# A 256-step recurrence in column form, with its steps written out and the layer's pieces placed in two gaps of each step

## What was changed

The new vector and its product with the Laplacian are kept as columns: each product is made by matmuls that take 32 columns of the matrix as weights and 32 repeats of the vector as the moving operand, and write to one 32-partition strip of a bank (`deflate`, and the second half of `laplacian`). The row form is still made, for the update of the projector alone; the two matmuls that make it have one column more each, whose sum gives the squared norm. ScalarE copies the row scaled by the reciprocal norm (`vcopy`) and makes the second half's update (`delta`), which GpSimd adds; VectorE adds the first half. `deflate` uses the projector of one step before, and a third group of matmuls that corrects it. The projector has two buffers. The VectorE passes over the identity and ScalarE's Square go away.

The steps are written out in sixteen phases and two trailing ones, not in a loop of two phases. The layer's pieces stand in two gaps of each step (`around`, slot 0 ahead of `laplacian`, slot 1 ahead of `deflate`), and the end of a window's work reaches over up to 26 later steps. Scores of two heads are made together, and the weighted sums of four heads (`attend`); the head's projections have a bank of their own. The residual sum of layer 0 goes from VectorE to GpSimd.

```diff
-        proj = sb("proj", [P, NB, NODES])
-        zc = sb("zc", [P, 2, NB])
-        w = sb("w", [P, NB])
+        STRIDE = P + NB
+        framed = sb("framed", [P, 2, NB * STRIDE])
+        zc = framed[:, :, P:P + NB]
...
-        sq = sb("sq", [P, NODES])
-        ssum = sb("ssum", [P, 1])
+        WIDE = 32
+        lanes = [ps[3], ps[6]]
+        newz = [bank[:, 0:WIDE + 1] for bank in lanes]
+        ROW = NB * (P + 1)
+        rows = [bank[:, P:P + ROW] for bank in lanes]
+        Ax = [bank[:, 388:388 + WIDE + 1] for bank in lanes[::-1]]
+        size = sb("size", [P, 1])
 
 
...
+        def trailing(p, j):
+
+            return [(W, t) for W, t in ((p - 1, j), (p - 2, STEPS + j)) if 0 <= W < WINDOWS]
 
...
+            def project(k, sp_):
+
+                pool.wait_ge(lz_delta, k + 1)
+                pool.tensor_tensor(projs[1 - sp_][:, 1, :], projs[sp_][:, 1, :], delta[:], ALU.add).then_inc(lz_q1, 1)
+
...
+            def maxima(p, j):
+
+                W, u = (p, (j - 1) // 2) if j else (p - 1, 7)
+                if not 0 <= W < WINDOWS:
+                    return
+                v, half = 8 * W + u, 1 - j % 2
+                dve.wait_ge(s_ps, 4 * W + u // 2 + 1)
+                wait_from(dve, p_rdy, v - 1)
+                if half == 0:
+                    highest(u, 0)
+                else:
+                    link(highest(u, 1))
+                    dve.tensor_scalar(nmx[:, u % 2, :], mx[:, u % 2, :], -SCALE, None, ALU.mult).then_inc(m_rdy, 1)
+
+            def recur(p, j):
+                k, sp_ = STEPS * p + j, j % 2
                 zk, rk, vrow = zc[:, sp_, :], scale[:, sp_:sp_ + 1], rows[sp_]
 
                 dve.wait_ge(lz_row, k + 1)
-                dve.wait_ge(lz_kept, k - sp_)
-                if sp_:
-                    dve.wait_ge(s_ps, v + 1)
-                    wait_from(dve, p_rdy, v - 1)
-                for b in range(NB):
-                    dve.tensor_tensor_reduce(junk[:, b * P:(b + 1) * P], vrow[:, b * P:(b + 1) * P], ident[:],
-                                             1.0, 0.0, ALU.mult, ALU.add, zc[:, sp_, b:b + 1]).then_inc(lz_vec, 1)
-                if sp_:
-                    highest(u, 0)
-                if tail_:
-                    tail(*before(i, s), (j, 0))
-                dve.wait_ge(lz_sq, k + 1)
-                inv_ready = D.inc(dve.reciprocal(rinv2[:], ssum[:]))
-                dve.tensor_scalar(rk.bitcast(mybir.dt.int32), ssum[:].bitcast(mybir.dt.int32), -0.5, RSQRT_BITS,
+                wait_from(dve, lz_kept, k - 1)
+                dve.tensor_copy(zk, newz[sp_][:, 0:NB]).then_inc(lz_vec, 1)
+                between(p, j)
+                dve.wait_ge(lz_norm, k + 1)
+                link(dve.tensor_reduce(size[:], vrow[:, P:P + NB], AX.X, ALU.add))
+                dve.reciprocal(rinv2[:], size[:]).then_inc(lz_inv, 1)
+                dve.tensor_scalar(rk.bitcast(mybir.dt.int32), size[:].bitcast(mybir.dt.int32), -0.5, RSQRT_BITS,
                                   ALU.mult, ALU.add).then_inc(lz_scale, 1)
-                dve.wait_ge(D.sem, inv_ready)
-                link(dve.tensor_scalar(w[:], zk, rinv2[:, 0:1], -1.0, ALU.mult, ALU.mult))
-                dve.scalar_tensor_tensor(proj[:, 0, :], vrow, w[:, 0:1], proj[:, 0, :], ALU.mult, ALU.add)
                 dve.wait_ge(lz_Ax, k + 1)
                 dve.wait_ge(lz_scale, k + 1)
-                dve.scalar_tensor_tensor(z[:], ps[5][:, 0:NB * P:P], rk, noise[:, :, bass.ds(k, 1)].rearrange("p b o -> p (b o)"),
+                dve.scalar_tensor_tensor(z[:], Ax[sp_][:, 0:NB], rk, noise[:, :, k:k + 1].rearrange("p b o -> p (b o)"),
                                          ALU.mult, ALU.add).then_inc(lz_z, 1)
-                dve.scalar_tensor_tensor(proj[:, 1, :], vrow, w[:, 1:2], proj[:, 1, :], ALU.mult, ALU.add).then_inc(lz_q, 1)
-                if sp_:
-                    link(highest(u, 1))
-                    dve.tensor_scalar(nmx[:, u % 2, :], mx[:, u % 2, :], -SCALE, None, ALU.mult).then_inc(m_rdy, 1)
-                if tail_:
-                    tail(*before(i, s), (j, 1))
-
...
+            def between(p, j):
+
+                maxima(p, j)
+                for W, t in trailing(p, j):
+                    tail(W, (t, 0))
+
...
-                act.wait_ge(lz_vec, 2 * k + 2)
-                act.wait_ge(lz_scale, k)
-                act.activation(sq[:], rows[sp_], ACT.Square, accum_out=ssum[:]).then_inc(lz_sq, 1)
-                if has_last and sp_:
-                    turned(*last)
-                if head_ and j < 4:
...
+            def turned(W, u):
+
+                act.wait_ge(pT_ps, 8 * W + u + 1)
+                wait_from(act, o_acc, 2 * W + u // 4)
+                act.activation(flat(pT[u % 4]), pT_b[:], ACT.Copy).then_inc(pT_sb[u % 2], 1)
+
...
+                if j == 10 and p + 1 < WINDOWS:
+                    head(p + 1, 0)
+                if p < WINDOWS:
+                    act.wait_ge(lz_norm, k + 1)
+                    act.wait_ge(lz_inv, k + 1)
+                    wait_from(act, lz_q0, k - 1)
+                    act.activation(vcopy[sp_][:, 0:ROW], rows[sp_], ACT.Copy, scale=rinv2[:, 0:1]).then_inc(lz_copy, 1)
+                if weighed:
+                    weigh(W, u, 0)
+                if p < WINDOWS:
+                    act.wait_ge(lz_copy, k + 1)
+                    wait_from(act, lz_q1, k)
+                    act.activation(halves(delta[:]), vhalves[sp_], ACT.Copy, scale=zc[:, sp_, 1:2]).then_inc(lz_delta, 1)
+                if weighed:
+                    weigh(W, u, 1)
...
-            def row(s, k):
-
-                for b, (ready, n) in enumerate(((lz_z, k + 1), (lz_q, k))):
-                    pe.wait_ge(ready, n)
-                    j = pe.matmul(rows[s], z[:, b:b + 1].to_broadcast([P, P]), proj[:, b, :], start=b == 0, stop=b == 1)
+            def deflate(s, k):
+
+                pe.wait_ge(lz_z, k + 1)
+                for h in range(NB):
+                    for b, lz_qb in enumerate((lz_q0, lz_q1)):
+                        if h == 0:
+                            wait_from(pe, lz_qb, k - 1)
+                        for c in range(4):
+                            at = h * P + 32 * c
+                            pe.matmul(newz[s][32 * c:32 * c + 32, h:h + WIDE], projs[1 - s][:, b, at:at + 32],
+                                      z[:, b:b + 1].to_broadcast([P, WIDE]), start=b == 0, stop=False)
+                    if h == 0:
+                        pe.wait_ge(lz_zw, k)
+                        pe.wait_ge(lz_copy, k)
+                    for c in range(4):
+                        j = pe.matmul(newz[s][32 * c:32 * c + 32, h:h + WIDE], vhalves[1 - s][:, h, 32 * c:32 * c + 32],
+                                      zw[:].to_broadcast([P, WIDE]), start=False, stop=True)
                 j.then_inc(lz_row, 1)
 
-            def laplacian(k, sp_):
...
+                pe.wait_ge(lz_z, 1)
                 for h in range(NB):
                     for b in range(NB):
-                        if h == 0:
-                            pe.wait_ge(lz_vec, 2 * k + b + 1)
-                        j = pe.matmul(ps[5][:, h * P:(h + 1) * P], laps[:, b, h * P:(h + 1) * P],
-                                      zc[:, sp_, b:b + 1].to_broadcast([P, P]), start=b == 0, stop=b == 1)
+                        for c in range(4):
+                            at = h * P + 32 * c
+                            j = pe.matmul(newz[0][32 * c:32 * c + 32, h:h + WIDE], projs[0][:, b, at:at + 32],
+                                          z[:, b:b + 1].to_broadcast([P, WIDE]), start=b == 0, stop=b == 1)
...
+            def laplacian(k, sp_):
+
+                pe.wait_ge(lz_vec, k + 1)
+                for b in range(NB):
+                    j = pe.matmul(rows[sp_][:, b * (P + 1):(b + 1) * (P + 1)], zc[:, sp_, b:b + 1].to_broadcast([P, P]),
+                                  framed[:, sp_, b * (P + 1):(b + 1) * (P + 1)], start=True, stop=True)
+                j.then_inc(lz_norm, 1)
+                for h in range(NB):
+                    for b in range(NB):
+                        for c in range(4):
+                            at = h * P + 32 * c
+                            j = pe.matmul(Ax[sp_][32 * c:32 * c + 32, h:h + WIDE], laps[:, b, at:at + 32],
+                                          zc[:, sp_, b:b + 1].to_broadcast([P, WIDE]), start=b == 0, stop=b == 1)
                 j.then_inc(lz_Ax, 1)
 
...
-                v = unit(i, s, u)
-                bb, hd = u // 4, u % 4
-                if u == 0:
-                    pe.wait_ge(k_sb[s], i + 1)
-                wait_from(pe, m_rdy, v - 1)
+                        pe.wait_ge(mean_rdy, 2 * W + 2)
+                for sb_ in range(2):
+                    j = pe.matmul(bank[:, bb * NODES:(bb + 1) * NODES], un[s][:, 2 * bb + sb_, :], adjT[:, sb_, :],
+                                  start=sb_ == 0, stop=sb_ == 1)
+                if bb:
+                    j.then_inc(gps[s], 1)
+
...
```

(200 more changed lines are left out.)

347 lines of the change are left out of this document (131 added, 216 removed).

## The computation

```python
def _L0_gnn_ref(h, W, adj):                      # 4 heads of 32
    qkv = h @ W
    ...
    scores = jnp.einsum('bhid,bhjd->bhij', q, k) / np.sqrt(HEAD_DIM) + mask
    attn = jax.nn.softmax(scores, axis=-1)
    out = jnp.einsum('bhij,bhjd->bhid', attn, v)
...
def _L1_gnn_ref(x, adj, ...):
    h = jax.nn.relu(jnp.einsum('ts,bsh->bth', adj, x @ Wg0 + bg0))
    h = jax.nn.relu(jnp.einsum('ts,bsh->bth', adj, h @ Wg1 + bg1))
    ...                                          # four LSTMs over windows of h
def _L2_gnn_ref(features, A, W1, b1, W2, b2):
    ...
    _, U = jnp.linalg.eigh(L_norm)
    ...
x = _layernorm(x + _L0_gnn_ref(x, L0_gnn_W, adj), axis=-1)
x = _layernorm(x + _L1_gnn_ref(x, adj, ...), axis=-1)
x = _layernorm(x + _L2_gnn_ref(x, adj, ...), axis=-1)
x = _layernorm(x + _L3_gnn_ref(x, adj, L3_gnn_W, L3_gnn_a), axis=-1)
```

## Baseline

| | |
|---|---|
| median of 3 runs | 2670.5 us (2670.32 to 2672.33) |
| the profiled execution's own time | 2673.88 us |
| its span | 2672.1 us, 30861 instructions |
| PE busy | 1754.6 us (66%), 7584 matmul records |
| DVE busy | 1820.8 us (68%) |
| ACT busy | 690.7 us (26%) |
| POOL busy | 144.6 us (5%) |
| mean granted TensorE clock | 0.829 of full speed |

### Profiler output for the unedited kernel

One profiled execution on the slowest core, in us unless ns is written; L12 is line 12 of the kernel. 1 busy time (PEld: TensorE's weight loads), 2 busy tenths in 40 slices (PEclk: granted clock), 3 DMA queues, 4 the chain that ended last, 5 costly groups with the idle time before them and its releaser, 6 DMA issues.

```text
span 2672.1 us, 30861 instructions
## 1 busy us (share of the span) xinstructions
PE 1754.6 (66%) x7584; PEld 1156.0 (43%) x7584; DVE 1820.8 (68%) x7981; ACT 690.7 (26%) x1859; POOL 144.6 (5%) x428
## 2 busy tenths in 40 slices
PE   5999999998989999960253555566763001367665
PEld 3666666666666666640021223332221001256554
DVE  4665656665666666639899777666566887667876
ACT  2333333333333333310042321222211000023222
POOL 1000000000000000000000000000000000011111
PEclk9999999999999999975576877787886555678887
DMA  2000000000000000000000000000000000000000
GB/s 66 1 9 9 8 8 8 8 8 9 8 8 8 8 9 4 1 0 0 0 0 0 0 0 0 0 0 0 0 0 0 0 0 0 0 28 20 31 31 16
DMA packets 30879, 20.93 MB, mean 8 GB/s; under 512 B 1680, under 2 KB 27696, under 8 KB 30768
## 3 DMA queue, kind: packets, MB, share of 16 engines
q1 hardware_dynamic: 30768, 19.88, 2.4%
HBM read 11.49 MB, written 4.19 MB: 6 GB/s over the span
## 4 chain that ended last, share of the span: by engine, by line
PE 49%; DVE 32%; issue 13%; ACT 2%; POOL 2%; SPq 0%; DVEq 0%; DMA 0%; POOLq 0%; ACTq 0%
PE bank L1252 10%; PE bank L1243 9%; PE bank L1453 7%; DVE arena L745 7%; DVE rec L743 5%; PE bank L1319 5%; PE bank L1455 5%; PE bank L1345 4%; DVE arena L783 3%; PE bank L1307 2%; DVE junk L644 2%; DVE rec L780 2%; ACT arena L1174 2%; POOL rstd L387 1%; PE bank L1300 1%
## 5 line engine op out<-in xcount | busy, mean ns | idle before, releaser
L1453 PE MATMUL bank<-arena,wih 128*128 x504 | 339.2, 792 | 280.3 <-DVE arena L829 198.4
L644 DVE CUSTOM_DVE_ANT_0 junk<-bank,ident 128x128 f32<-128x128 f32 x512 | 129.7, 289 | 346.6 <-PE bank L1243 322.7
L1252 PE MATMUL bank<-zc,laps 128*128 128x128 f32 x2048 | 295.0, 286 | 79.1 <-DVE zc L644 79.0
L1252 PEld LDWEIGHTS bank<-zc,laps 128*128 128x128 f32 x2048 | 252.3, 192 | 151.7 <-DVE zc L644 149.6
L1453 PEld LDWEIGHTS bank<-arena,wih 128*128 128x128 f32 x504 | 112.0, 229 | 424.5 <-issue 415.3
L1243 PE MATMUL bank<-proj,z 128*128 128x256 f32 x1028 | 286.7, 402 | 0.8 <-DVE z L659 0.8
L745 DVE SCALAR_TENSOR_TENSOR arena<-rec,cb,arena 128x14 f32<-128x14 f32 x1270 | 239.4, 230 | 22.5
L1174 ACT ACTIVATE arena<-bank,bias 128x512 f32<-128x512 f32 (+1 forms) x252 | 140.8, 636 | 395.9 <-PE bank L1455 319.2
L743 DVE RECIPROCAL rec<-arena 128x28 f32<-128x28 f32 x635 | 207.1, 326 | 17.0
L1243 PEld LDWEIGHTS bank<-proj,z 128*128 128x128 f32 x1028 | 179.7, 192 | 80.2 <-DVE z L659 45.4
L1125 ACT ACTIVATE sq<-bank 128x256 f32<-128x256 f32 x256 | 98.1, 383 | 395.7 <-DVE zc L644 395.2
(11 more groups left out here) (373 smaller groups left out, 2712.3 us busy)
## 6 DMA issues: line engine op xcount, KB each, us to landing
arena<-in_x_dram SPq DMA_DIRECT2D x32, 256.0 KB, 2.9
arena<-arena SPq DMA_DIRECT2D x16, 256.0 KB, 2.4
out_dram<-arena SPq DMA_DIRECT2D x16, 256.0 KB, 2.3
adj_sb<-in_adj_dram SPq DMA_DIRECT2D x1, 256.0 KB, 3.3
w<-in_L_gnn_W_dram SPq DMA_DIRECT2D x1, 192.0 KB, 2.3
w<-in_L_gnn_W_dram SPq DMA_DIRECT2D x3, 64.0 KB, 2.1
wg<-in_L_gnn_Wg_dram SPq DMA_DIRECT2D x2, 64.0 KB, 2.1
bg<-in_L_gnn_bg_dram SPq DMA_DIRECT2D x2, 64.0 KB, 2.7
```

The lines of the kernel that those rows point to most:

```text
L644: dve.tensor_tensor_reduce(junk[:, b * P:(b + 1) * P], vrow[:, b * P:(b + 1) * P], ident[:], 1.0, 0.0, ALU.mult, ALU.add, zc[:, sp_, b:b + ...
L1252: j = pe.matmul(ps[5][:, h * P:(h + 1) * P], laps[:, b, h * P:(h + 1) * P], zc[:, sp_, b:b + 1].to_broadcast([P, P]), start=b == 0, stop=b ...
L1453: j = pe.matmul(dst, wih[:, c, :], window(i, s, p_, nbat, nw, t), start=True, stop=t == 0)
```

## Expected

TensorE's time per step, then the loop of waits, was taken to bound: a 2.7 us loop plus 0.6 us for long pieces makes 3.3 us, saving about 1.05 us over 256 steps, 270 us; predicted 2400 us, between 2270 and 2600.

## Measured

New time over old: 0.8788, so faster.

The kernel after takes 2346.2 us (median of 4 runs, 2345.86 to 2351.67) against 2671.4 us for the kernel before in the same call: a ratio of 0.8788, 95% interval 0.8772 to 0.8803. The profiled execution has a span of 2349.9 us, a mean granted clock of 0.812 and 65686 instructions.

What follows compares the result with a forecast made beforehand.

Steps and rivals of the forecast that it cites:

- long pieces of the layer that overfill their gap: In the recurrence's steps: scores and sums too long for their gap add about 0.6 us a step on average.
- TensorE's time per step is what counts: In the recurrence: TensorE, busy 369 of 400 us, sets the step; once its work falls, the loop of waits counts too.
- Small records at 1.1 us a step: Column products: 80 records take 2.2 us one by one, 0.6 us with four strips side by side; 1.1 us taken.
- About 0.6 us a step back from heads side by side: Layer's sums and scores: handling heads in fours and twos gives back about 0.6 us a step.
- About 3.0 us of TensorE work left: Each recurrence step: some 3.0 us of TensorE work remains after the savings on products and heads.
- A step was forecast at 3.3 us: Recurrence step after the change: the 2.7 us loop plus about 0.6 us for long pieces, 3.3 us.
- the step of before was taken as 4.35 us: Recurrence before the change: 92 steps in 400 us, 4.35 us each, about 1110 us for 256.
- The loop at 2.7 us: Recurrence's waits: small records 1.1 us, row 0.45, z operation 0.21, copy and some four hand-overs 0.9; 2.7 us.
- VectorE does not bind: In the recurrence: VectorE's 245 us busy in 400 falls and does not limit the step.
- The strongest way to end slower: Recurrence: no record overlap with unhidden weight loads, or lower clock; step 4.8 us, 2785 us in all; slower 0.12.
- the later stages stay: Behind the recurrence: the later stages' time does not change; 256 steps save about 270 us.

## Afterwards

### Why the forecast of 2400 us came out 54 us above the measured 2346 us

The forecast had the direction and the mechanism right. Its miss lies mostly in one term, the 0.6 us a step that it added for long pieces of the layer that overfill their gap.

**The main cause.** The kernel went from 2671 to 2346 us since TensorE, the limit before and after, has about 1.3 us less to do or to wait for in each of 256 steps, and the largest part of it exists only because matmuls that write to different 32-partition strips run at the same time. This was shown for the sums and for the products. With the four heads' weighted sums written to one strip, a group of 16 records took 3.51 us in place of 0.95 us and the kernel 2421.7 us. And the same 32 small records of a column product, added to each step, took 0.39 us over four strips and 1.10 us on one. At that price the 80 small records of a step would cost 2.8 us in place of 0.96 us, 1.8 us more, and a step saved only 1.3 us in all; that the column form would then be slower than the row form is worked out, not run.

The Trainium skill says the same in "TensorE: Matmul & The Clock Gate", Part 3: Packing small matmuls, where tiles of the array run concurrently and three column tiles gave 2.38 times the speed. The trace agrees in kind: four column strips gave 3.51 / 0.95 = 3.7 times.

**What made up the gain**, per step of 4.31 us before and 3.03 us after, from the two chains:

- the two products: 0.89 us and 0.88 to 1.07 us before, 1.41 us after, so 0.36 to 0.55 us;
- four heads' sums in 0.95 us in place of 4 x 0.98 us: 5.9 us a window of 16 steps, 0.37 us;
- two heads' scores in 1.06 us in place of 2 x 1.06 us: 4.2 us a window, 0.27 us;
- TensorE's idle time: 31 of 400 us (92 steps) before, 12 of 400 us (133 steps) after, 0.25 us.

They make 1.25 to 1.44 us; measured were 1.27 us. It is a tally from single pieces of the chains and no proof of each share: the transposes, for one, and the 0.27 us that the product of before took longer behind a wait are not in it.

**Each step of the forecast.**

- That TensorE's time per step is what counts was right: it is 97% busy after. With the vector written 64 times in place of 32, TensorE had 0.46 us more to do in a step, and 94 of these 118 us reached the time.
- Small records at 1.1 us a step, between 0.6 us (four strips at once) and 2.2 us (one by one): measured 0.96 us. Both bounds were too low, since the price is not the columns' alone: a record took 0.011 us even with 4 columns, and 0.035 us on one strip, which makes 2.8 us. That 1.1 us came near is in part luck, for it was a value between two wrong bounds.
- About 0.6 us a step back from heads side by side: 0.37 us for the sums and 0.27 us for the scores, right.
- About 3.0 us of TensorE work left: measured 0.97 x 3.03 = 2.94 us.
- The mis-sized term: 0.6 us a step for long pieces that overfill their gap. It was added to a loop of 2.7 us as if every gap without a piece stood empty; measured, a step is 0.09 us longer than TensorE's work, which fits the trailing pieces filling the other gaps too. A step was forecast at 3.3 us and took 3.03 us, and 0.27 us x 256 = 69 us is more than the whole miss of 54 us. The other 15 us went the other way: the step of before was taken as 4.35 us and was 4.31 us (10 us), and 4 us came behind the recurrence. The forecast gave the placing in two gaps no term of its own. With all pieces moved behind the Laplacian product TensorE waited 0.26 us in each step for the copied vector and the kernel took 2435.7 us, so two gaps are worth 90 us: without them the faster products run into the loop.
- The loop at 2.7 us: pieces of steps that waited add up to an estimate of 2.5 us, 0.71 us for the row, 0.82 us for the norm, its scale and `z` on VectorE, 0.73 us for the product with the projector and 0.23 us for the copy, each with its hand-overs. The forecast had the Laplacian product on the loop, but its 0.39 us run beside the norm and are hidden by it. The loop is close behind TensorE's work: one more waited-for VectorE copy of 0.16 us cost 30 us.
- VectorE does not bind: right, it was busy 282 of 400 us, 2.1 us a step where it was 2.7 us.
- The strongest way to end slower asked for records that do not overlap or a clock at its lower level. Neither came: the granted clock was 0.99 to 1.00 from 60 to 800 us, which is all but the end of the recurrence. With 4 moving columns in place of 32 it was 0.93 from 60 to 300 us, and the kernel took 2366.6 us.
- That the later stages stay was right but for 4 us between the recurrence and the LSTMs.

**Still open.** What writing the steps out in sixteen phases did by itself was not measured: it is bound up with pieces that reach over more than two phases. The scores' part (0.27 us) is read from the chains only, and it is another overlap: two heads' scores read their inputs from different 32-partition strips and write whole banks. In both one-strip kernels the matmuls of a group also write to the same columns of the bank, so strip and place were not taken apart; that four records in a row on one place left the sums at 0.94 us, as long as the other heads had other strips, speaks for the strip. The move of the scaling by the reciprocal norm to ScalarE was not taken back by itself.

### What to carry to other kernels

Where TensorE is the limit and a matmul uses few output partitions, write neighbours to different 32-partition strips and look in the chain at what a group of records takes against one alone: 16 records took 0.95 us on four strips and 3.51 us on one. When such a change makes TensorE's work shorter than the loop behind it, its worth depends on filling both gaps of the loop (90 us here). Count records as well as time: 32 more a step cost twice their own 0.39 us, since TensorE then also stood still, most likely for want of instructions.

### What the runs showed of the hardware that was not expected

- The overlap hardly depends on the order of the matmuls. Four records in a row on one strip, then the next strip, left the sums at 0.94 us (2347.3 us in all), and the products strip by strip cost 21 us of the 180 that were expected if it did.
- A small record with its weight load took 11 ns with 4 moving columns, 12 ns with 32 and 19 ns with 64 over four strips, and 35 ns with 32 on one strip. The Trainium skill gives about 25 ns as the least distance of two matmuls, however few their columns ("TensorE: Matmul & The Clock Gate", Wait — 56ns, not 53.3ns?); over four strips the trace went to less than half of it.
- TensorE most likely can run out of instructions. With 112 small records in each step in place of 80 it stood still for 37 of 400 us, at 13038 matmul records in that time, and nearly every long stop ended 1.2 to 1.6 us after a 16 KB packet of the instruction queue; the kernel after had 12380 records and stood still for 2.8 us. Over its whole execution the looped kernel before moved 17 packets on this queue, the written-out kernel after 98 in 400 us alone.
- The granted clock was 0.93 in place of 0.99 from 60 to 300 us with 4 moving columns in place of 32, although TensorE was busy 95% of the time in both.
